# A two-layer gated cross-attention block on eight cores: another order of loads, subtractions and first spreads, routing matmuls over 128 rows, and the first expert begun ahead of the logits

## The diff under test

On the sync queue the biases (`late_in`) and the weights of the second attention load ahead of all of W1. On ScalarE's queue the context loads behind the four copies of the constant rows. On TensorE the first keys are spread before the values are projected, and the last query spread is put inside the attention; in both attentions `less_max` of the next head stands before `weigh`. ScalarE rounds two parts of W2 in halves between exponentials of the second attention, and copies `wsel` at its end. `wsel` has 128 rows, of which 112 are zero, and the transposed routing weights are written into the block of zeros. In the last step the first expert's hidden layer stands before the logits, and VectorE takes x3's low part, and then x3 itself, from PSUM. Two filler matmuls at the end are gone. GpSimd clears `wsel` and splits the first part of W1 before it forms the powers of the quantized weights.

```diff
@@ -103,7 +103,7 @@
 
             a, b = ROWS_AT[name]
             return rows[32 * t:32 * t + n, a:b]
-        wsel = sb("wsel", [2 * E, E * 128], F32R)
+        wsel = sb("wsel", [128, E * 128], F32R)
         wkv = two("wkv", [128, NT * 128 + D])
         wqo = two("wqo", [128, NT * 128 + D])
         wfr, wdq, wdT, wrT = (sb(n, [128, w]) for n, w in (("wfr", D), ("wdq", D), ("wdT", D), ("wrT", E)))
@@ -131,7 +131,7 @@
         vst = two("vst", [128, 2, H, 32])
         row_max = sb("row_max", [128, 2, 2, H], F32R)
         P = sb("P", [128, 2, 4, 512])
-        wsel_raw = P[0:2 * E, :, :, 384:512].rearrange("p t i n -> p (t i) n")
+        wsel_raw = sb("wsel_raw", [2 * E, E * 128])
         pvs = sb("pvs", [128, 2, S])
         rsum = sb("rsum", [128, 2, 8, 2])
         on = sb("on", [128, 2, D])
@@ -152,7 +152,7 @@
         gap, egap, den = (sb(n, [128, 2, 1]) for n in ("gap", "egap", "den"))
         tw = sb("tw", [128, 2, 2])
         wc = sb("wc", [128, 2, 2 * E], F32R)
-        wT = minus_eyes[0:2 * E, 0:S]
+        wT = zeros[0:2 * E]
 
         wbc = w1raw[:, 0:E * S].rearrange("p (e q) -> p e q", e=E)
         hr = P[:].rearrange("p e i q -> p e (i q)").rearrange("p e (f q) -> p e f q", f=2 * FB)[:, :, 0:FB]
@@ -252,17 +252,15 @@
                     ("v0_in", wkv[0][:, NT * 128:], kv0[:, NT * 128:]), ("bv_in", late[:, 0:128], late_in[:, 0:128]),
                     ("o0_in", wqo[0][:, NT * 128:], qo0[:, NT * 128:])):
                 sp.dma_start(dst, src).then_inc(s[name], 16)
-            w1_chunk(0)
             for dst, src in ((maskc[:], mask_col), (sider, side_row.to_broadcast([128, S])), (maskr[:], mask_row.to_broadcast([128, S]))):
                 sp.dma_start(dst, src).then_inc(s["side_in"], 16)
-            w1_chunk(1)
-            for name, dst, src in (("ffn_w_in", wfr[:], w_ffn), ("late_in", late[:, 128:], late_in[:, 128:]), ("bv1_in", bv_row, late_in[0:1, 128:256])):
+            for name, dst, src in (
+                    ("late_in", late[:, 128:], late_in[:, 128:]), ("ffn_w_in", wfr[:], w_ffn), ("bv1_in", bv_row, late_in[0:1, 128:256]),
+                    ("kv1_in", wkv[1][:], kv1), ("qo1_in", wqo[1][:], qo1)):
                 sp.dma_start(dst, src).then_inc(s[name], 16)
-            w1_chunk(2)
-            w1_chunk(3)
-            for name, dst, src in (
-                    ("kv1_in", wkv[1][:], kv1), ("qo1_in", wqo[1][:], qo1),
-                    ("router_w_in", wrT[:], w_router), ("wsel_in", wsel_raw, wsel_in.rearrange("p (e n) -> p e n", e=E)), ("w2_in", w2raw[:], w2)):
+            for h in range(4):
+                w1_chunk(h)
+            for name, dst, src in (("router_w_in", wrT[:], w_router), ("wsel_in", wsel_raw[:], wsel_in), ("w2_in", w2raw[:], w2)):
                 sp.dma_start(dst, src).then_inc(s[name], 16)
             for qt in range(2):
                 sp.wait_ge(s["out_sb"], qt + 1)
@@ -403,11 +401,12 @@
                     last = pe.transpose(QS[:, tp, qt * 128:qt * 128 + 128], pvs[:, tp, qt * 128:qt * 128 + 128], ident)
                 last.then_inc(s["pvT_ps"], 1)
 
-            def attention(l):
+            def attention(l, between):
 
                 for n in range(3):
                     query_scores(l, n)
                 key_scores(l, 0)
+                between()
                 keep_warm(WARM["first"][l], key_bank(0)[:, 0:S], start=False)
                 less_max(l, 0)
                 for p in range(H // 2):
@@ -418,12 +417,12 @@
                         if n < H:
                             key_scores(l, n)
                     less_max(l, 2 * p + 1)
-                    if p >= 2:
-                        weigh(l, p // 2 - 1, p % 2)
-                    else:
+                    if p < 2:
                         keep_warm(WARM["pair"][l], key_bank(2 * p + 2)[:, 0:S], start=False)
                     if p < H // 2 - 1:
                         less_max(l, 2 * p + 2)
+                    if p >= 2:
+                        weigh(l, p // 2 - 1, p % 2)
                 turn_weighted(l, 0)
                 for kt in range(2):
                     weigh(l, NT - 1, kt)
@@ -513,22 +512,26 @@
             project_natural("k", 0, ctxT)
             pe.wait_ge(s["lnxT_sb"], 1)
             project_natural("q", 0, xnT[0])
-            pe.wait_ge(s["v0_in"], 16)
-            values(0, QS[:, 3])
             keep_warm(WARM["split"], QS[:, 2, 0:S])
             pe.wait_ge(s["rows_sb"], 1)
             pe.wait_ge(s["spread_set"], 4)
-            for kind in "kq":
-                pe.wait_ge(s[f"{kind}0_lo"], 1)
-                for t in range(NT):
-                    if (kind, t) == ("q", 3):
-                        pe.wait_ge(s["v0_sb"], 2)
-                    stack_spread(kind, 0, t)
+            pe.wait_ge(s["k0_lo"], 1)
+            for t in range(NT):
+                stack_spread("k", 0, t)
+            pe.wait_ge(s["v0_in"], 16)
+            values(0, QS[:, 3])
+            pe.wait_ge(s["q0_lo"], 1)
+            for t in range(NT - 1):
+                stack_spread("q", 0, t)
             pe.wait_ge(s["tri_set"], 6)
             pe.wait_ge(s["rounded"], 3)
             column_ready("k", 0, 0)
             keep_warm(WARM["spread"][0], KS[:, 2, 0:S])
-            attention(0)
+
+            def last_spread():
+                pe.wait_ge(s["v0_sb"], 2)
+                stack_spread("q", 0, NT - 1)
+            attention(0, last_spread)
             pe.wait_ge(s["o0_in"], 16)
             project(0)
 
@@ -572,18 +575,19 @@
             for t in range(NT):
                 stack_spread("q", 1, t)
             keep_warm(WARM["spread"][1], QS[:, 1, 0:S])
-            attention(1)
+            attention(1, lambda: None)
             project(1)
 
             waiting("lnz", "x3_sb", QS[:, 0, 0:S])
             turn_normed("lnz", W)
             keep_warm(WARM["x3"], QS[:, 0, 0:S])
+            hidden(0)
             pe.wait_ge(s["router_w_in"], 16)
             pe.wait_ge(s["x3T_sb"], 1)
             for qt in range(2):
                 last = pe.matmul(KS[:, 2, qt * E:qt * E + E], half(x3T, qt), wrT[:], start=True, stop=True)
             last.then_inc(s["logits_ps"], 1)
-            for e in range(3):
+            for e in range(1, 3):
                 hidden(e)
             pe.wait_ge(s["weights_sb"], 1)
             for qt in range(2):
@@ -602,10 +606,9 @@
                         pe.wait_ge(s["wbc_sb"], e)
                     for k in range(2):
                         g = 2 * e + k
-                        last = pe.matmul(KS[:, 2, k * S:k * S + S], wsel[:, g * 128:g * 128 + 128], wT, start=True, stop=True)
+                        last = pe.matmul(KS[:, 2, k * S:k * S + S], wsel[:, g * 128:g * 128 + 128], zeros[:], start=True, stop=True)
                     last.then_inc(s["wbc_ps"], 1)
 
-            keep_warm(WARM["last"], QS[:, 0, 0:S])
             pe.wait_ge(s["acc_sb"], E - 1)
             for qt in range(2):
                 pe.matmul(Z[qt], half(acc, qt), ident, start=True, stop=False)
@@ -653,10 +656,16 @@
                     for kt in range(2):
                         act.activation(to[:, kt], of[:, kt], ACT.Identity, scale=keepc[:, kt:kt + 1]).then_inc(s["v1_sb"], 1)
 
-            def split_high(dst, src, k, wait, signal):
+            def split_high(dst, src, k, wait, signal, part=None):
 
                 n = E * FB * 128 // 4
-                copy(dst[:, k * n:k * n + n], src[:, k * n:k * n + n], f"w1_in{k}" if wait == "w1_in" else wait, 16, signal)
+                a, z = k * n, k * n + n
+                if part is not None:
+                    a, z = a + part * n // 2, a + part * n // 2 + n // 2
+                act.wait_ge(s[f"w1_in{k}" if wait == "w1_in" else wait], 16)
+                ins = act.activation(dst[:, a:z], src[:, a:z], ACT.Copy)
+                if part != 0:
+                    ins.then_inc(s[signal], 1)
 
             def attention(l):
                 for t in range(NT):
@@ -664,11 +673,14 @@
                         copy(pvs[:, 0], WV[0], "weighed_ps", 4 * l + 2, "pvs_sb")
                     for i in range(4):
                         exp_head(l, t, i)
+                        if l == 1 and t in (1, 2) and i % 2 == 1:
+                            split_high(w2h, w2raw, t + 1, "w2_in", "w2h_sb", i // 2)
                 copy(pvs[:, 1], WV[1], "weighed_ps", 4 * l + 4, "pvs_sb")
                 if l == 0:
                     split_high(w1h, w1raw, 1, "w1_in", "w1h_sb")
                 else:
-                    split_high(w2h, w2raw, 3, "w2_in", "w2h_sb")
+                    act.wait_ge(s["wsel_blank"], 1)
+                    copy(wsel[0:2 * E], wsel_raw[:], "wsel_in", 16, "wsel_sb")
                 copy(onT[:], QS[:, 2, 0:S], "onT_ps", l + 1, "onT_sb")
 
             def relu(e):
@@ -685,10 +697,10 @@
                 act.activation(hh[:, e % 2, FB - 1], QS[:, 2 * (e % 2) + 1, S:], ACT.Relu, bias=c("b1")[:, k:k + 1]).then_inc(s["hh_act_sb"], 1)
 
```

(18 more changed lines are left out.)

## What the kernel has to compute

```python
x = x + tanh(g_xattn[0]) * L0_xattn(layernorm(x), ctx, Wq, bq, Wk, bk, Wv, bv, Wo, bo)   # 16 heads, block mask
x = x + tanh(g_ffn[0])   * L0_ffn(layernorm(x), weight, bias)                            # fp6 grid, blocks of 32
x = x + tanh(g_xattn[1]) * L1_xattn(layernorm(x), ctx, attn_bias, pad_mask, ...)
x = x + tanh(g_ffn[1])   * L1_ffn(layernorm(x), Wr, br, W1, b1, W2, b2, gamma, beta)

def L1_ffn(tgt, ...):
    logits = tgt @ Wr.T + br                          # 256 x 8
    top_v, top_i = top_k(logits, 2)
    router_w = sum(one_hot(top_i) * softmax(top_v))   # 256 x 8
    h = relu(einsum('bsd,efd->bsef', tgt, W1) + b1)   # 8 experts, width 512
    o = einsum('bsef,edf->bsed', h, W2) + b2
    return layernorm(tgt + einsum('bsed,bse->bsd', o, router_w)) * gamma + beta
```

## Baseline

| what | value |
|---|---|
| median of three runs | 111.59 us |
| the profiled execution, by its own time | 110.98 us |
| span of that execution, slowest core (3) | 109.1 us |
| spans of the eight cores | 105.8 to 109.1 us |
| mean granted clock of the slowest core | 0.894 (the others 0.943 to 0.959) |
| busy on the slowest core: TensorE, VectorE, ScalarE, GpSimd | 98.4, 69.4, 55.0, 48.1 us |
| TensorE's share of the chain that ended last | 77% |
| hidden layers of the first three experts (36 matmuls) on core 3 | 76.38 to 80.69 us |

### One profiled run, no edit

How to read it: one execution, slowest core, us unless ns; L and a number is a source line. 1 busy time by engine, 2 the same in 40 slices (tenths; PEclk the granted TensorE clock), 3 DMA queues, 4 the chain that set the end, 5 groups by cost and what they waited for, 6 DMA issues and landing times.

```text
span 109.1 us, 2308 instructions; the slowest of 8 cores (105.8 to 109.1 us)
## 1 busy us (share of the span) xinstructions
PE 98.4 (90%) x845; PEld 79.0 (72%) x845; DVE 69.4 (64%) x217; ACT 55.0 (50%) x126; POOL 48.1 (44%) x71
## 2 busy tenths in 40 slices
PE   5999999999998999588999999869999999999730
PEld 5978986676576799386775555547998988898630
DVE  4437777447085992522797660452999499999761
ACT  0545365442241176972676676412699567864000
POOL 7559986700940322079999900175000053333220
PEclk9999999855555558999999999999999999999995
DMA  3995999999200000000000000000000000000001
GB/s 61 265 262 107 147 282 310 284 352 324 87 0 6 0 3 0 0 0 0 0 6 0 0 0 0 6 0 0 0 3 0 6 0 0 0 0 0 0 0 48
DMA packets 3500, 6.99 MB, mean 64 GB/s; under 512 B 785, under 2 KB 2194, under 8 KB 3362
## 3 DMA queue, kind: packets, MB, share of 16 engines
q1 hardware_dynamic: 3170, 6.55, 21.7%
q10 hardware_dynamic: 320, 0.30, 1.0%
HBM read 6.72 MB, written 0.13 MB: 63 GB/s over the span
## 4 chain that ended last, share of the span: by engine, by line
PE 77%; issue 5%; DVE 5%; ACT 4%; DMA 3%; POOL 1%; POOLq 1%; DVEq 0%
PE KS L279 9%; PE KS L377 9%; PE W L394 8%; PE QS L336 6%; PE QS L472 4%; PE QS L279 4%; PE QS L377 4%; PE QS L478 4%; PE QS L475 3%; PE KS L495 3%; DMA xin<-in_x 3%; PE KS L497 3%; PE KS L496 3%; PE KS L290 2%; PE QS L403 2%
## 5 line engine op out<-in xcount | busy, mean ns | idle before, releaser
L644 ACT ACTIVATE P<-KS 128x320 f32<-128x320 f32 (+1 forms) x24 | 12.3, 517 | 10.9 <-PE KS L377 10.9
L279 PE MATMUL QS<-zeros 128*128 128x256 f32 x66 | 12.5, 333 | 1.6 <-DVE zeros L967 1.2
L279 PE MATMUL KS<-zeros 128*128 128x256 f32 x70 | 13.0, 323 | 1.0 <-ACT stacks_sb L634 0.9
L954 DVE TENSOR_TENSOR stacks_sb<-P,stacks_sb 128x512 fp32r<-128x512 f32 x16 | 13.2, 822 | 0.6
L1048 POOL TENSOR_TENSOR w2l<-w2raw,w2h 128x1024 fp32r<-128x1024 f32 x4 | 9.4, 2364 | 8.1 <-ACT w2h L621 8.1
L680 ACT ACTIVATE P<-QS,late 128x256 f32<-128x256 f32 x32 | 12.7, 494 | 0.0
L279 PEld LDWEIGHTS KS<-zeros 128*128 128x128 f32 x70 | 10.7, 220 | 2.3 <-ACT stacks_sb L634 1.1
L812 DVE TENSOR_REDUCE row_max<-QS 128x2 fp32r<-128x512 f32 x16 | 10.2, 687 | 3.2 <-PE QS L336 3.2
L279 PEld LDWEIGHTS QS<-zeros 128*128 128x128 f32 x66 | 10.5, 229 | 2.3 <-DVE zeros L967 1.2
L377 PE MATMUL KS<-minus_eyes,row_max 128*128 128x256 f32 (+2 forms) x48 | 11.8, 330 | 0.0
L377 PEld LDWEIGHTS KS<-minus_eyes,row_max 128*128 128x128 f32 x48 | 7.8, 203 | 4.6 <-DVE row_max L812 2.1
(11 more groups left out here) (231 smaller groups left out, 232.1 us busy)
## 6 DMA issues: line engine op xcount, KB each, us to landing
w1raw<-in_w SPq DMA_DIRECT2D x4, 512.0 KB, 10.3
w2raw<-in_w SPq DMA_DIRECT2D x1, 2048.0 KB, 14.4
late<-in_late SPq DMA_DIRECT2D x1, 408.0 KB, 10.7
wkv<-in_kv SPq DMA_DIRECT2D x1, 320.0 KB, 10.8
wqo<-in_qo SPq DMA_DIRECT2D x1, 320.0 KB, 11.0
wkv<-in_kv SPq DMA_DIRECT2D x1, 256.0 KB, 3.8
wqo<-in_qo SPq DMA_DIRECT2D x1, 256.0 KB, 5.2
xin<-in_x SPq DMA_DIRECT2D x1, 128.0 KB, 3.2
```

The costliest lines, as they stand in the source:

```text
L279: pe.matmul(dst, zeros[:, 0:128], zeros[:], start=start, stop=True, skip_group_check=True)
L644: act.activation(P[:, t % 2, i, a:z], key_bank(n)[:, a:z], ACT.Exp, scale=SCALE).then_inc(s["exp_sb"], 1)
L954: dve.tensor_tensor(hl[:, e % 2, f], hr[:, e % 2, f], hh[:, e % 2, f].bitcast(F32), ALU.subtract).then_inc(s["hl_sb"], 1)
```

## Timing with the edit

The kernel now needs 1.9% less time.

The changed kernel takes 109.63 us against 111.8 us, medians of 10 runs each; the ratio is 0.981, with a 95% interval of 0.974 to 0.987. In some executions of either kernel a few cores are granted the lower clock for longer and the time is some per cent higher; the ratio leaves those out. The profiled execution took 110.45 us by its own time (110.98 before), with spans of 102.9 to 108.7 us on the eight cores.

A forecast was written before the change was run, and what follows sets the result against it. TensorE was taken to set the pace from the router on. The terms summed as 111.6 + 1.5 - 0.4 + 0.3 = 113.0 us, or 112.8 with some of the pause hidden; range 110.9 to 114.4.

The forecast's parts named there:

- +1.5 us at the router: Last step: logits behind the first expert's hidden layer come about 1.6 us later, delaying VectorE's rounding and the first output; +1.5 us.
- -0.4 ahead of the second attention: Before the second attention: wsel's copy no longer delays the key columns, so filler matmuls start about 0.4 us sooner; -0.4 us.
- +0.3 at the start: Start: context load behind four row loads makes the key projection about 1 us later; reordered spreads return about 0.7; +0.3 us.
- nothing for the rest: Routing matmuls with 128 rows, dropped end fillers and the weighing's new place in attention: 0 us.
- The rival with 109.8 us: Half clock between 22 and 42 us: new loads and GpSimd's earlier split halve it on the slowest core; faster by over 1%: 0.16.
- the new place of the weighing: In attention: moving the weighing leaves TensorE the same work; 0 us.
- with 128 rows stream the same columns: Routing matmuls in the experts: 128 rows of weights stream the same columns, so they cost the same; 0 us.
- TensorE as the pace from the router on: From the router to the end: TensorE's matmuls leave no gap, so a pause put there moves the end.
- The 0.7 us credited to the new order of spreads: Start: spreading keys before values, and first queries before values on VectorE, gives back about 0.7 us.

## Looking back

### Why the prediction was wrong

The forecast was 112.8 us, slower by 1%, and the kernel got 1.9% faster. It added +1.5 us at the router, -0.4 ahead of the second attention, +0.3 at the start, and nothing for the rest. The two largest gains were not in it, and the largest loss, the start, was there with less than a tenth of its size.

- **Main cause, missed: a GpSimd subtraction held VectorE.** Before, GpSimd subtracted 128x1024 values for W1's low part (2.36 us) just when VectorE had a 128x128 product in SBUF to do. That product took 2.47 us, against 0.29 where GpSimd was quiet; the result of the first attention stood behind it, and TensorE waited 2.39 us. This was so on six of the eight cores. With that wait TensorE fell to the lower of its two clock levels (granted 0.50, 1.2 GHz), on core 0 until about 41 us, and the quantized layer took 10.4 us there instead of 8.03. The change runs the subtraction 5.6 us earlier on that core, and TensorE waits 0.26 us. With this part alone undone the kernel took 113.83 us instead of 109.63, with the hold back on all eight cores (the kernel before took 112.49 beside the one and 111.8 beside the other, so the part is worth about 3% by the two ratios). The Trainium skill, SBUF — State Buffer, "SBUF: two separate sides", calls the port pair that VectorE and GpSimd share "an exclusive lock, not a bandwidth split" for a VectorE operation with two SBUF inputs against a GpSimd operation that reads SBUF: the one that starts first has it to its end. The trace agrees: the subtraction started 0.03 us ahead of the product (28.49 and 28.52), and the product ended 0.14 us after it (30.99 and 30.85).
- **The rival with 109.8 us, and luck.** The prediction named the move of this split as the strongest way to a faster end (109.8 us, by half of a stretch of half clock between 22 and 42 us on the slowest core), with a chance of 0.16 for faster by over 1%. The measured 109.63 us is next to it, in part by luck: it knew neither the hold nor the 4 us that the start lost. It looked at the slowest core, which is one of the two where the clock fell at about 21 us, in the middle of the attention and ahead of the hold; there the product took 0.29 us. It had not asked why the same product took 2.47 us on the other cores. Why the clock fell on those two, and why this is gone in the changed kernel's profile, stays open.
- **Missed: TensorE's time depends on the order.** The prediction said that the new place of the weighing leaves the same work, 0 us. With the weighing put back the attentions took 0.85 and 0.98 us longer (111.07 us in all); in the kernel before, its move alone gave 110.54 instead of 112.41 us. In the rows the same matmuls take 0.17 us less for each pair of heads with one change of the weights' shape fewer (two instead of three), and six times 0.17 are 1.02, near to the 0.85 and 0.98 measured. The Trainium skill, TensorEngine Tiling (Array Packing), "Key Properties", says that a change of tiling mode drains the engine; the trace agrees, by those 0.17 us, but no run here separates the change of shape from the rest of the order. The same step failed for the routing matmuls "with 128 rows stream the same columns": 0.64 us from the hidden layer to the next output became 0.35. That 128 rows are the reason is argued from these rows and from the run with the old router order, which kept the gain; it was not tried alone.
- **Misread: what sets the pace in the experts.** The prediction took TensorE as the pace from the router on, as its matmuls leave no gap. From the first experts on VectorE has no gap either (13.57 of 14 us busy, an expert about every 2.8 us, in both kernels). So of the 1.23 us that TensorE saved by the four routing pairs only 0.54 reached the end.
- **Mis-sized: the start.** Forecast +0.3, measured +4.0. The context's load did go out 1.9 us later, but its first matmul started 2.45 us later (6.57 to 9.02), and TensorE, idle for 3.35 us on core 0, had half its clock there until about 14.5 us: from the context's first matmul to the first scores the cores took 6.64 us instead of 5.09. The 0.7 us credited to the new order of spreads did not show: with the context loaded first again, and no half clock, that stretch took 5.33 us, still more than 5.09. Its first matmul came at 7.29 us then, and not at 6.57, so up to 0.7 us of the 2.45 has another cause than ScalarE's queue; the rest of the new load order and the scatter between executions were not separated.
- **Right: the router.** Forecast +1.5, measured +1.56; with the old order put back the stage took 8.78 us again and the kernel 107.72. The pause had no slack behind it: VectorE's splits of the hidden values stand behind the router, and the first output 4.35 us behind the logits, as before (4.37).
- **Right in kind: ahead of the second attention.** Forecast -0.4, measured -0.23 where the clock was full; on two of the eight cores it was not, the stage took up to 8.56 us there, and the mean is +0.15.

So the sum of the stages is +4.00 - 3.67 - 0.25 - 1.92 + 0.15 - 0.98 + 1.56 - 0.54 = -1.65 us.

What stays open: how a gain on most cores becomes a gain of the slowest. The GpSimd order alone, in the kernel before, made the middle core (the median of the eight cores' spans) 3.65 us faster, and the time showed no difference (112.2 beside 112.41); loading the context first in the changed kernel made the middle core 2.7 us faster and the time no better (110.29). So the hold's price in the time is shown by taking its cure out of the changed kernel, and not by putting it alone into the kernel before, where the new order in attention alone did show (110.54). In the kernel with the GpSimd order alone and in the one with the context first TensorE waits on most cores for no more than 1.4 us at a time up to x2 (behind the quantized layer), and in both one core or another then spends a long stretch at half clock, once from 21 to 45 us. The six other kernels, before and changed among them, have a longer wait on most cores (1.6 to 4.2 us at the context, or 2.4 to 3.4 at the hold), and their slowest cores stood 1.4 to 2.6 us above the middle one, against 5.3 and 5.7 us. That one such wait spares the clock elsewhere is a guess from eight kernels; it wasn't tried by itself, and the kernel before had single runs of 117.0, 118.96 and 121.21 us too.

### What to carry to other kernels

Before costing a change, look on every core, and not on the slowest alone, for an operation far longer than others of its size, and see which GpSimd operation ran beside it; moving that one can be worth more than anything on TensorE's own path. On TensorE, keep matmuls of one shape of weights together: count the changes of shape, not only columns. A load moved behind others on the same issuing engine is late by their issue times at least, and if TensorE waits for it, it can cost a stretch of half clock as well. Before calling an engine the one that sets the pace, see whether another is without a gap too. And when the metric is the slowest core, judge a change by the middle core and by the spread: three microseconds on the one can vanish in the other.

### What the runs showed of the hardware that was not expected

- A 128x128 product of VectorE took 2.46 to 2.47 us instead of 0.29 when it met a 2.36 us subtraction of GpSimd, on 22 cores in three kernels, and each time ended 0.14 to 0.15 us after it. The same, smaller, is left in both kernels in the experts, where VectorE sets the pace: its 128x512 subtraction takes 1.11 us beside a GpSimd operation and 0.69 without. Core 0 of the kernel before:

```profile
81.42 0.69 DVE L954 TENSOR_TENSOR stacks_sb<-P,stacks_sb 128x512 fp32r<-128x512 f32 x1
...
88.04 0.73 POOL L1149 TENSOR_TENSOR w1raw<-w1raw 128x256 f32<-128x256 f32 x1
88.22 1.11 DVE L954 TENSOR_TENSOR stacks_sb<-P,stacks_sb 128x512 fp32r<-128x512 f32 x1
```

- Once the clock is full, a stage takes the same time on all cores to 0.05 us (16.18 to 16.23 us for the first attention, 8.03 to 8.04 for the quantized layer); nearly all of the difference between cores (102.9 to 108.7 us) is the arrival of the first loads and the stretches of half clock.
- The half clock can also come without a wait of microseconds: on core 0 of the kernel with the GpSimd order alone it came after a gap of 0.55 us in the first attention, and stayed for 24 us. On core 3 of the kernel before it came at about 21 us, after TensorE had been busy for 1.74 of 2 us and then for 2.00 of 2, and stayed until about 41.6.
